# Differential attention and a mixture of experts on one core: q and k in two float32r parts, heads in 32-row bands, maxima interleaved by the parity of heads

## The chip, the cores and the metric

One core of a Trainium2 chip runs the whole kernel. The metric is the device time of an execution in microseconds. The kernel has five engines that run side by side and meet at semaphores: TensorE (PE; its weight loads are shown apart as PEld), VectorE (DVE), ScalarE (ACT), GpSimd (POOL) and SyncE (SP), which issues nearly all DMAs.

## The reference

x is 4 x 1024 x 256, normalised to xn. The output is x + attention(xn) + experts(xn), cut here to what matters:

```python
qkv = xn @ w_qkv.T; q, k, v = split(qkv)             # 16 heads; q, k: (B,N,16,2,8); v: (B,N,16,16)
a1 = softmax(q[...,0,:] @ k[...,0,:].T * 8**-0.5) @ v     # per batch and head: 1024 x 1024 scores
a2 = softmax(q[...,1,:] @ k[...,1,:].T * 8**-0.5) @ v
o = a1 - lam * a2                                    # lam: a scalar from four vectors of 8
o = rms_norm(o, sub_norm_w) * 0.2
attention = o @ w_proj.T + b_proj
# experts: 8 of them, 2 per token by the largest logits, 1024 slots each, tokens over the limit dropped
h = gelu(rows[e] @ w_gate[e]); eo[e] = h @ w_down[e] # 256 -> 1024 -> 256
experts = g1 * eo[slot1] + g2 * eo[slot2]
```

So there are 64 heads g (4 batches by 16), each with two halves s = 0, 1 (the two softmaxes), and a contraction of only 8 per half.

## The kernel before

**Precision by stacks.** q and k are wanted with nearly float32 precision from single passes of TensorE. Each is split into three bf16 parts (`split`, L798 to 808, after ScalarE's first part at L646), written to `q_stack` and `k_stack` in DRAM (L404), and read back by `load_head` (L373) so that six products of parts lie one under the other in the rows of one contraction: 6 x 8 = 48 rows (`STACK`). `Q_RUNS` and `K_RUNS` say which part goes to which rows, in 18 DMAs a head. Half s of a head stands in partitions 64 s to 64 s + 47 of a slot of `heads_qk`; there are 10 slots (`RING`), in three places: `qk_ring`, `arena_q` and what was `w_qk`.

**Maxima and scores.** The softmax needs the maximum of each query's row before the scores are formed with keys on the partitions. `smax(m)` (L1045) multiplies q by k for 128 queries and 512 keys, both halves (a pair of maxima: 2 matmuls into 2 banks), and VectorE reduces them (L866); there are 16 pairs per head. When a head's 16 are done, VectorE joins the two halves of the keys (`neg_join`, L873), GpSimd splits the negated maximum into two bf16 numbers (`neg_split`, L584, L587), VectorE turns them (`neg_turn`, L881), and eight DMAs (`neg_rows_in`, L392) write them as rows 48 and 49 of the head's q. k has two rows of ones there, written by 20 DMAs (L425). So `scores_t` (L1063), with 50 rows, gives scores minus maxima; ScalarE takes the exponential of each 128 x 512 bank (L712) and `pv` (L1075) multiplies by V with a column of ones beside its 16 columns (`VP` = 17), in float32, four outputs in the four 32-column groups of the array. The sums go through `o_raw` (ScalarE, L691), are turned (L1150, four loads of the identity), taken (L701) and scaled on GpSimd.

**Stages.** First: layer norm, V and the router's logits, then the q and k projection (L1024), two banks at a time, beside the scatter of token rows to the experts' slots by GpSimd (L507, 64 indirect DMAs). Second: 16 steps of experts, two per expert, each with 48 gate matmuls of 512 columns (L1110), 96 down matmuls of 256 columns (L1130), 8 transposes of rows (L1093) and 8 pairs of maxima in four groups of two pairs. Weights and activations there are two float32r parts. Third: `attention_step(g)` for 64 heads, 8 blocks `kt` of 128 keys. Each block issues, in TensorE's order: half of an earlier block's `pv`, a score, a pair of maxima in the order (1, 0) of the halves, a score, the other half of `pv`, a score, a pair, a score. Last: the projection of the normed output, 32 tiles.

**The order of the maxima.** It is written out by hand. The experts do the first 128 pairs (`EARLY`), heads 0 to 7. In attention every block has two slots; `takes_pair` leaves out slot 12 of each head, and slot 4 of every second one. Pairs go in the order of heads, the whole of one head before the next; `pairs_before` counts them, and `join_slot(h)` and `neg_turn_slot(h)` = join + 8 say where a head's join and turn stand in VectorE's order. Pair m may be issued when the reduction of pair m - 2 is done.

**SyncE's order.** Zeros, V (L369), the parts of q and k (L404, with a wait for each), down weights, the wait for the last parts and for the scatter, two chunks of rows (L420), weights of expert 1, the ones (L425), heads 0 to 3 with their V (L378, L382), then the steps. TensorE waits for head 0 at the first pair, after two gate groups of step 0.

**The parts' loop.** ScalarE's first part of projection n waits for the DMAs of n - 2 (two slots of parts); VectorE makes the rest (L803), the second part (L807) and the third (L808).

## Time and profile before

| | us |
|---|---|
| median of 3 runs | 1843.49 (1842.41 to 1845.02) |
| the profiled execution's own time | 1844.5 |
| its span | 1842.6 |

The page, shortened to the engines' busy time and the slices of the span:

| engine | busy us | share | instructions |
|---|---|---|---|
| TensorE matmul | 1715.9 | 93% | 15490 |
| TensorE weight load | 743.7 | 40% | 15490 |
| VectorE | 1480.5 | 80% | 1672 |
| ScalarE | 1382.7 | 75% | 2622 |
| GpSimd | 514.7 | 28% | 1012 |

In 40 slices (tenths busy; PEclk is the granted clock, 9 being full):

```profile
PE   6573899999999999999999999999999999999998
DVE  5663577777776799999999999999999999999813
ACT  4122344544454699999999999999999999999993
POOL 0376000000000045454555555451212121212140
PEclk9796899999999899999999999999999999999999
DMA  8587323321220311111111111111111111100002
```

The first four slices are the start, the next nine the experts, the rest attention and the last projection. Matmuls are pipelined, so the time from the start of one to the start of the next is what it costs, not its marked duration. A float32 matmul appears as two matmul instructions.

### The profile page before, as it was taken

The page shows a single profiled execution, that of the slowest core. Times are in us where ns is not written, and L with a number is a line of the kernel's source. Part 1 is how long each engine was busy: PE and PEld are TensorE (multiplying, and loading weights), DVE is VectorE, ACT ScalarE, POOL GpSimd, SP SyncE. Part 2 cuts the span into 40 slices and gives each one's busy share as a digit, 9 for nine tenths or more (in the row PEclk, how much of TensorE's full clock was granted, in tenths as well). Part 3 has the DMA queues.
Part 4 walks back from the last instruction along what each step waited for, and adds up shares of the span by engine and source line. Part 5 has one row for each costly group of instructions (what it writes and reads, how often), then busy time and mean ns, then how long its engine had stood idle before and what let it go on. Part 6 is the DMA issues. An engine that isn't in the chain of part 4 may idle for free.

```text
span 1842.6 us, 39524 instructions
## 1 busy us (share of the span) xinstructions
PE 1715.9 (93%) x15490; PEld 743.7 (40%) x15490; DVE 1480.5 (80%) x1672; ACT 1382.7 (75%) x2622; POOL 514.7 (28%) x1012
## 2 busy tenths in 40 slices
PE   6573899999999999999999999999999999999998
PEld 5321688888888422222222222222222222222226
DVE  5663577777776799999999999999999999999813
ACT  4122344544454699999999999999999999999993
POOL 0376000000000045454555555451212121212140
PEclk9796899999999899999999999999999999999999
DMA  8587323321220311111111111111111111100002
GB/s 290 187 247 245 92 90 98 101 92 38 79 92 24 114 34 49 34 49 34 45 39 49 36 45 38 48 35 31 24 31 24 31 25 29 26 11 5 5 1 92
DMA packets 105737, 122.36 MB, mean 66 GB/s; under 512 B 25768, under 2 KB 79656, under 8 KB 104528
## 3 DMA queue, kind: packets, MB, share of 16 engines
q1 hardware_dynamic: 99408, 103.06, 19.3%
q0 software_dynamic: 6144, 16.79, 2.9%
q8 instruction: 122, 2.00, 0.5%
q14 instruction: 63, 0.52, 0.1%
HBM read 72.77 MB, written 46.40 MB: 65 GB/s over the span
## 4 chain that ended last, share of the span: by engine, by line
PE 64%; ACT 26%; POOL 4%; issue 2%; DVE 2%; SPq 1%; DMA 1%; ACTq 0%; DVEq 0%
ACT arena_t L712 24%; PE banks L1075 18%; PE banks L1063 11%; PE banks L1130 10%; PE banks L1110 10%; PE banks L1045 8%; POOL slot_rows L507 4%; PE banks L1150 2%; ACT o_raw L691 2%; PE banks L996 2%; PE banks L1214 2%; PE banks L1093 1%; SPq L425 1%; DMA arena_x<-x_in 0%; PE banks L1007 0%
## 5 line engine op out<-in xcount | busy, mean ns | idle before, releaser
L866 DVE TENSOR_REDUCE row_half<-banks 128x2 f32<-128x1024 f32 x1024 | 1187.2, 1216 | 148.5 <-PE banks L1045 146.7
L712 ACT ACTIVATE arena_t<-banks 128x512 f32<-128x512 f32 x2048 | 1083.2, 599 | 47.0 <-PE banks L1063 21.3
L1075 PE MATMUL banks<-arena_t,v_ring 128*17 128x256 f32 x8192 | 643.4, 386 | 25.2 <-ACT o_raw L691 25.1
L1075 PEld LDWEIGHTS banks<-arena_t,v_ring 128*17 128x17 f32 x8192 | 136.3, 95 | 409.9 <-issue 242.3
L1063 PE MATMUL banks<-arena_q 50*128 50x512 bf16 x960 | 284.2, 383 | 0.0
L1063 PE MATMUL banks<-qk_ring 50*128 50x512 bf16 x896 | 266.6, 389 | 5.0 <-DVE arena_r L923 2.5
L1045 PE MATMUL banks<-arena_q 48*128 48x512 bf16 x960 | 270.9, 385 | 0.1
L1045 PE MATMUL banks<-qk_ring 48*128 48x512 bf16 x896 | 251.7, 385 | 12.1 <-DMA qk_ring<-k_stack 10.5
L676 ACT ACTIVATE arena_t<-banks 128x512 f32<-128x512 f32 x128 | 76.5, 598 | 222.7 <-PE banks L1110 214.1
L584 POOL TENSOR_TENSOR neg_parts<-row_neg,ones_bf 128x16 bf16<-128x16 f32 x64 | 16.6, 259 | 723.9 <-DVE row_neg L873 723.7
L1130 PE MATMUL banks<-w_parts,hidden_parts 128*128 128x256 f32 x1536 | 196.3, 286 | 0.0
L1130 PEld LDWEIGHTS banks<-w_parts,hidden_parts 128*128 128x128 f32 x1536 | 187.1, 192 | 13.6 <-issue 13.6
L1110 PE MATMUL banks<-rows_parts,w_parts 128*128 128x512 f32 x768 | 190.4, 401 | 2.0 <-issue 2.0
L1110 PEld LDWEIGHTS banks<-rows_parts,w_parts 128*128 128x128 f32 x768 | 143.3, 191 | 44.9 <-issue 16.4
L1063 PEld LDWEIGHTS banks<-arena_q 50*128 50x128 bf16 x960 | 63.2, 93 | 202.1 <-ACT arena_t L712 177.6
L1063 PEld LDWEIGHTS banks<-qk_ring 50*128 50x128 bf16 x896 | 61.2, 94 | 198.4 <-ACT arena_t L712 168.6
L904 DVE TENSOR_TENSOR hidden_parts<-arena_t,hidden_parts 128x512 fp32r<-128x512 f32 x128 | 86.4, 687 | 52.1 <-ACT hidden_parts L678 52.1
L519 POOL TENSOR_TENSOR inv_sum<-inv_sum,half_factor 128x16 f32<-128x16 f32 x64 | 13.8, 216 | 400.5 <-DVE inv_sum L935 400.5
L1024 PE MATMUL banks<-arena_t,w_qk 128*128 128x512 f32 x128 | 60.9, 623 | 32.6 <-DVE arena_q L803 32.6
L678 ACT CAST hidden_parts<-arena_t 128x512 fp32r<-128x512 f32 x128 | 79.4, 621 | 4.1
L646 ACT ACTIVATE arena_q<-banks 128x1024 bf16<-128x1024 f32 x16 | 16.4, 1023 | 81.6 <-DMA q_stack<-arena_q 52.2
L507 POOL DMA_INDIRECT slot_rows<-arena_x,dest_i x64 | 69.3, 1084 | 24.7 <-issue 19.2
(133 smaller groups left out, 1323.7 us busy)
## 6 DMA issues: line engine op xcount, KB each, us to landing
slot_rows<-arena_r SPq DMA_DIRECT2D x8, 1024.0 KB, 8.8
arena_r<-slot_rows SPq DMA_DIRECT2D x16, 512.0 KB, 4.6
expert_rows<-arena_r SPq DMA_DIRECT2D x16, 512.0 KB, 3.2
q_stack<-arena_q SPq DMA_DIRECT2D x24, 256.0 KB, 3.6
k_stack<-arena_q SPq DMA_DIRECT2D x24, 256.0 KB, 3.6
arena_q<-q_stack SPq DMA_DIRECT2D x360, 16.0 KB
qk_ring<-q_stack SPq DMA_DIRECT2D x336, 16.0 KB
v_heads<-arena_v SPq DMA_DIRECT2D x4, 1088.0 KB, 6.8
```

Of the source, the lines that this page charges most:

```text
L507: nc.gpsimd.indirect_dma_start(out=slot_rows, out_offset=bass.IndirectOffsetOnAxis(ap=dest_i[:, c, t:t + 1], axis=0), in_=xn[:, t, :], in_ ...
L676: nc.scalar.activation(hidden[:, LO, f, :], banks[:, f % 2, :], ACT.Gelu).then_inc(gelu_done, 1)
L678: nc.scalar.copy(hidden_parts[:, HI, f, :], hidden[:, LO, f, :]).then_inc(hidden_high, 1)
L712: nc.scalar.activation(probs[:, kt % PSLOTS, q, :], banks[:, ST_BANKS[ring_place(i) % 3], :], ACT.Exp).then_inc(exp_done, 1)
L866: nc.vector.tensor_reduce(halves[:, :, j // 2], banks[:, SMAX_PAIRS[m % 2]:SMAX_PAIRS[m % 2] + 2, :], AX.X, ALU.max, negate=True).then_inc ...
L904: nc.vector.tensor_tensor(hidden_parts[:, LO, f, :], hidden[:, LO, f, :], hidden_parts[:, HI, f, :].bitcast(F32), ALU.subtract).then_inc(h ...
L1024: mm = pe.matmul(banks[:, 2 * (n % 2) + half, :], w_qk[:, c, m * P:(m + 1) * P], xn_t[:, c, b * N + half * CH:b * N + (half + 1) * CH], st ...
L1045: mm = pe.matmul(banks[:, SMAX_PAIRS[m % 2] + s, :], heads_qk[g % RING][rows, 0, qt * P:(qt + 1) * P], heads_qk[g % RING][rows, 1, h * CH: ...
L1063: pe.matmul(banks[:, ST_BANKS[place % 3], :], heads_qk[g % RING][rows, 1, kt * P:(kt + 1) * P], heads_qk[g % RING][rows, 0, qh * CH:(qh + ...
L1075: mm = pe.matmul(banks[QUAD * q:QUAD * q + VP, OT_BANK, columns], v_ring[:, g % SLOTS, kt, :], probs[:, kt % PSLOTS, q, columns], start=(k ...
L1110: mm = pe.matmul(banks[:, f % 2, :], gate_parts[e % 2][:, w, c, f * P:(f + 1) * P], rows_parts[:, r, c, :], start=(c == 0 and i == 0), sto ...
L1130: mm = pe.matmul(down, hidden_parts[:, h, f, t * P:(t + 1) * P], down_parts[e % 2][:, w, f, :], start=(f == 0 and i == 0 and t % 2 == 0), ...
```

## The change

- q and k are split into two float32r parts (ScalarE the first, VectorE the second in one pass), kept in one DRAM tensor `qk_stack` of float32 with q's two parts beside k's two. Three slots of parts instead of two.
- Three products of parts (high x high, high x low, low x high) make 24 rows. With two rows of negated maxima that is 26; rows 26 to 31 are filled so that they add zero (q zeros, k ones). Two heads share a slot: half s of head g stands in the band of 32 partitions at 32 (2 (g mod 2) + s). Five slots hold ten heads. Each head is read by six DMAs, q and k together.
- GpSimd fills the slots with zeros and ones (`set_ones`): slot 0 at the beginning, the others after the last part has been written. The 20 DMAs of ones are gone.
- SyncE issues heads 0 and 1 ahead of its wait for the scatter.
- Maxima use 24 rows, scores all 32. The order of pairs alternates: in the experts even and odd heads by turns; in attention, while an even head is scored, pairs of odd heads are taken, and the other way round. `takes_pair` leaves out slot 12 and, in two of four heads, slot 4, but from head 46 on nothing.
- The negated maxima are two float32r parts; VectorE turns 32 x 32 blocks of float32. Joins and turns follow the rank in which heads are finished (`joins`, `rank`), and the join stands ahead of the slot's pair. `row_half` has four places instead of two.
- V's ring has 32 columns (`VB`), the last 15 zeroed once by GpSimd; the DMA of V writes 17 of 32 columns, in pieces of 68 bytes. `pv` gives 32 output partitions per group instead of 17.

```diff
-NTERM = 6
+NTERM = 3
...
-NPART = 3
-
-Q_RUNS = ((0, 1, 0), (1, 1, 0), (2, 1, 0), (3, 1, 1), (4, 1, 1), (5, 1, 2))
-K_RUNS = ((0, 3, 0), (3, 2, 0), (5, 1, 0))
-HEAD_DMAS = 2 * (len(Q_RUNS) + len(K_RUNS))
-
-
-
-HALF = 64
+NPART = 2
+
+TERM_PARTS = ((0, 2), (1, 2), (0, 3))
+HEAD_DMAS = 2 * len(TERM_PARTS)
 SROWS = STACK + NEG
+BAND = 32
+VB = 32
+FULL_FROM = 46
+PAIRS = 5
+PART_SLOTS = 3
...
-        q_stack = nc.dram_tensor("q_stack", (G, 2, NPART, HD, N), BF16, kind="Internal").ap()
-        k_stack = nc.dram_tensor("k_stack", (G, 2, NPART, HD, N), BF16, kind="Internal").ap()
+        qk_stack = nc.dram_tensor("qk_stack", (G, 2, 2 * NPART, HD, N), F32, kind="Internal").ap()
...
+        heads_qk = nc.alloc_sbuf_tensor_at("heads_qk", [P, PAIRS * 2 * N], F32R, offset=heads_at)[:, :].rearrange(
+            "p (k i n) -> p k i n", k=PAIRS, i=2)
+        parts = nc.alloc_sbuf_tensor_at("parts", [P, PART_SLOTS * 2 * N], F32R, offset=heads_at + 4 * 2 * N)[:, :].rearrange(
+            "p (s c n) -> p s c n", s=PART_SLOTS, c=NPART)
+        w_qk = nc.alloc_sbuf_tensor_at("w_qk", [P, KC * 2 * D], F32, offset=heads_at + 4 * (PAIRS * 2 * N - KC * 2 * D))[:, :].rearrange(
+            "p (k n) -> p k n", k=KC)
...
-            return j != 12 and not (j == 4 and g % 2 == 1)
-
-        pairs_before = [EARLY]
+            return g >= FULL_FROM or j != 12 and not (j == 4 and g % 4 >= 2)
+
+        pairs, pair_in_slot = [(2 * i + r % 2, r // 2) for i in range(EARLY // (4 * TB)) for r in range(4 * TB)], []
+        later = [iter([(g, j) for g in range(EARLY // (2 * TB) + parity, G, 2) for j in range(2 * TB)]) for parity in range(2)]
         for t in range(2 * TB * G):
-            pairs_before.append(min(2 * TB * G, pairs_before[t] + takes_pair(t)))
+            g = t // (2 * TB)
+            pair = (next(later[1 - g % 2], None) or g >= FULL_FROM and next(later[g % 2], None)) if takes_pair(t) else None
+            pair_in_slot.append(len(pairs) if pair else None)
+            if pair:
+                pairs.append(pair)
+        assert sorted(pairs) == [(g, j) for g in range(G) for j in range(2 * TB)]
+        last_pair = [pairs.index((g, 2 * TB - 1)) for g in range(G)]
+        joins = sorted(range(G), key=lambda h: last_pair[h])
+        rank = [joins.index(h) for h in range(G)]
...
             def load_head(g):
+                k = g // 2 % PAIRS
+                if g < RING and g % 2 == 0:
+                    sp.wait_ge(ones_set, 2 * k + 2)
                 for s in range(2):
-                    for plane, stack, runs in ((0, q_stack, Q_RUNS), (1, k_stack, K_RUNS)):
-                        for at, terms, part in runs:
-                            row = HALF * s + at * HD
-                            sp.dma_start(heads_qk[g % RING][row:row + terms * HD, plane, :],
-                                         stack[g, s, part:part + terms].rearrange("j d n -> (j d) n")).then_inc(head_in[g % RING], 16)
+                    band = BAND * (2 * (g % 2) + s)
+                    for j, (q, kk) in enumerate(TERM_PARTS):
+                        sp.dma_start(heads_qk[band + j * HD:band + (j + 1) * HD, k, :, :].bitcast(F32),
+                                     qk_stack[g, s, q:kk + 1:kk - q].rearrange("c d n -> d c n")).then_inc(head_in[g % RING], 16)
 
             def load_v(g):
-                sp.dma_start(v_ring[:, g % SLOTS].rearrange("p t w -> p (t w)"),
-                             v_heads[g].rearrange("p t w -> p (t w)")).then_inc(v_in[g % SLOTS], 16)
+                sp.dma_start(v_ring[:, g % SLOTS, :, 0:VP], v_heads[g]).then_inc(v_in[g % SLOTS], 16)
...
+            load_head(0)
+            load_head(1)
...
-            for k in range(RING):
-                for s in range(2):
-                    sp.dma_start(heads_qk[k][HALF * s + STACK:HALF * s + SROWS, 1, :], ones_bf[0:NEG, :]).then_inc(ones_in, 16)
             for g in range(SLOTS):
-                load_head(g)
+                if g >= 2:
+                    load_head(g)
...
+            def set_ones(k):
+                nc.gpsimd.memset(heads_qk[:, k, 0, :].bitcast(F32), 0.0).then_inc(ones_set, 1)
+                nc.gpsimd.memset(heads_qk[:, k, 1, :].bitcast(F32), 1.0).then_inc(ones_set, 1)
+
+            set_ones(0)
...
+            pool.wait_ge(qk_psum, 4 * B)
+            for k in range(1, PAIRS):
+                set_ones(k)
...
-                nc.vector.scalar_tensor_tensor(out=rest[:, s, :], in0=banks[:, 2 * s:2 * s + 2, :].rearrange("p a n -> p (a n)"),
-                                               scalar=SCALE if n % 4 < 2 else 1.0, in1=parts[:, s, 0, :],
-                                               op0=ALU.mult, op1=ALU.subtract).then_inc(rest_ready, 1)
-                dve.wait_ge(rest_ready, n + 1)
-                link(nc.vector.tensor_copy(parts[:, s, 1, :], rest[:, s, :]))
-                nc.vector.tensor_tensor(parts[:, s, 2, :], rest[:, s, :], parts[:, s, 1, :], ALU.subtract).then_inc(parts_ready, 1)
+                nc.vector.scalar_tensor_tensor(out=parts[:, n % PART_SLOTS, 1, :], in0=banks[:, 2 * s:2 * s + 2, :].rearrange("p a n -> p (a n)"),
+                                               scalar=SCALE if n % 4 < 2 else 1.0, in1=parts[:, n % PART_SLOTS, 0, :].bitcast(F32),
+                                               op0=ALU.mult, op1=ALU.subtract).then_inc(parts_ready, 1)
...
+            def band(g, s, rows):
+                first = BAND * (2 * (g % 2) + s)
+                return slice(first, first + rows)
...
-                    rows = slice(HALF * s, HALF * s + STACK)
-                    mm = pe.matmul(banks[:, SMAX_PAIRS[m % 2] + s, :], heads_qk[g % RING][rows, 0, qt * P:(qt + 1) * P],
-                                   heads_qk[g % RING][rows, 1, h * CH:(h + 1) * CH], start=True, stop=True)
+                    rows = band(g, s, STACK)
+                    mm = pe.matmul(banks[:, SMAX_PAIRS[m % 2] + s, :], heads_qk[rows, g // 2 % PAIRS, 0, qt * P:(qt + 1) * P],
+                                   heads_qk[rows, g // 2 % PAIRS, 1, h * CH:(h + 1) * CH], start=True, stop=True)
...
-                rows = slice(HALF * s, HALF * s + SROWS)
-                pe.matmul(banks[:, ST_BANKS[place % 3], :], heads_qk[g % RING][rows, 1, kt * P:(kt + 1) * P],
-                          heads_qk[g % RING][rows, 0, qh * CH:(qh + 1) * CH], start=True, stop=True).then_inc(st_psum, 1)
+                rows = band(g, s, BAND)
+                pe.matmul(banks[:, ST_BANKS[place % 3], :], heads_qk[rows, g // 2 % PAIRS, 1, kt * P:(kt + 1) * P],
+                          heads_qk[rows, g // 2 % PAIRS, 0, qh * CH:(qh + 1) * CH], start=True, stop=True).then_inc(st_psum, 1)
...
-                    mm = pe.matmul(banks[QUAD * q:QUAD * q + VP, OT_BANK, columns], v_ring[:, g % SLOTS, kt, :],
+                    mm = pe.matmul(banks[QUAD * q:QUAD * q + VB, OT_BANK, columns], v_ring[:, g % SLOTS, kt, :],
```

## Rows read from the trace of the kernel before

**Rows 1.** windows: us, busy and instructions by engine, granted clock, DMA share, GB/s

```profile
231.13:257.43 26.30, 26.30 (x171) 21.78 (x169) 19.21 (x24) 12.52 (x19) 1.14 (x2) 1.00 0.39 125
...
1100.00:1118.30 18.30, 17.90 (x196) 4.67 (x192) 16.89 (x18) 17.52 (x35) 9.28 (x19) 1.00 0.16 40
...
1765.00:1782.00 17.00, 16.66 (x164) 5.33 (x164) 0.25 (x1) 16.70 (x35) 2.96 (x9) 1.00 0.01 2
...
140.00:158.00 18.00, 7.12 (x16) 2.60 (x15) 12.42 (x16) 4.98 (x7) 14.09 (x13) 0.78 0.82 253
```

**Rows 2.** TensorE's timeline in attention: start us, us, what

```profile
1108.02 0.39 PE L1063 MATMUL banks<-arena_q 50*128 50x512 bf16 x2
...
1108.34 0.63 PE L1075 MATMUL banks<-arena_t,v_ring 128*17 128x256 f32 x8
...
1111.13 0.39 PE L1063 MATMUL banks<-arena_q 50*128 50x512 bf16 x1
1111.13 0.60 PE L1045 MATMUL banks<-qk_ring 48*128 48x512 bf16 x2
...
1111.36 0.38 PE L1063 MATMUL banks<-arena_q 50*128 50x512 bf16 x1
...
1111.67 0.63 PE L1075 MATMUL banks<-arena_t,v_ring 128*17 128x256 f32 x8
...
1112.23 0.39 PE L1063 MATMUL banks<-arena_q 50*128 50x512 bf16 x1
```

**Rows 3.** chain of waits, attention: start us, us, what

```profile
1097.58 0.49 ACT o_raw L691
...
1115.99 0.49 ACT o_raw L691
```

**Rows 4.** ScalarE's timeline, the last heads

```profile
1764.69 0.59 ACT L691 COPY o_raw<-banks 128x512 f32<-128x512 f32 x1
...
1781.97 0.59 ACT L691 COPY o_raw<-banks 128x512 f32<-128x512 f32 x1
```

**Rows 5.** chain of waits, in the experts

```profile
226.28 0.54 PE banks L1045 x4
...
226.82 4.31 PE banks L1110 x18
```

**Rows 6.** groups by line, weight loads: busy us, mean ns, idle before

```profile
L1063 PEld LDWEIGHTS banks<-arena_q 50*128 50x128 bf16 x960 | 63.2, 93 | 202.1 <-ACT arena_t L712 177.6 <-issue 18.4
...
L1130 PEld LDWEIGHTS banks<-w_parts,hidden_parts 128*128 128x128 f32 x1536 | 187.1, 192 | 13.6 <-issue 13.6
...
L1075 PEld LDWEIGHTS banks<-arena_t,v_ring 128*17 128x17 f32 x8192 | 136.3, 95 | 409.9 <-issue 242.3 <-ACT arena_t L712 112.2 <-ACT o_raw L691 55.0
```

**Rows 7.** timeline of weight loads, the four loads of the identity

```profile
1103.05 0.42 PEld L1150 LDWEIGHTS banks<-ident,o_raw 128*128 128x128 f32 x4 [0.42 <-ACT arena_t L712]
```

**Rows 8.** VectorE's timeline, late in attention

```profile
1691.14 4.62 DVE L866 TENSOR_REDUCE row_half<-banks 128x2 f32<-128x1024 f32 x4 [0.27 <-PE banks L1045]
...
1696.41 3.49 DVE L866 TENSOR_REDUCE row_half<-banks 128x2 f32<-128x1024 f32 x3 [0.49 <-PE banks L1045]
...
1745.02 2.54 DVE L946 RECIPROCAL arena_r<-arena_r 128x384 f32<-128x384 f32 x1
```

**Rows 9.** SyncE's queue, one head's negated maxima

```profile
1743.30 5.13 SPq L392 DMA_DIRECT2D qk_ring<-neg_blocks  x8
```

**Rows 10.** DMA issues by line: count, KB each, median us to landing

```profile
v_ring<-v_heads SPq DMA_DIRECT2D x64, 68.0 KB, 1.9
```

**Rows 11.** SyncE's queue between the parts and head 0

```profile
151.43 6.29 SPq L404 DMA_DIRECT2D k_stack<-arena_q  x6
...
184.96 2.11 SPq L378 DMA_DIRECT2D qk_ring<-q_stack  x6
```

**Rows 12.** TensorE's timeline at the start of the experts

```profile
177.58 4.51 PE L1110 MATMUL banks<-rows_parts,w_parts 128*128 128x512 f32 x12 [2.04 <-issue]
...
192.59 1.03 PE L1045 MATMUL banks<-qk_ring 48*128 48x512 bf16 x4 [10.49 <-DMA qk_ring<-k_stack]
```

More of the change, by code:

```diff
@@ L220, in build_program @@
         part1_ready = sem("part1_ready")
-        rest_ready = sem("rest_ready")
         parts_ready = sem("parts_ready")
-        parts_out = [sem(f"parts_out{i}") for i in range(2)]
+        parts_out = [sem(f"parts_out{i}") for i in range(PART_SLOTS)]
         v_psum = sem("v_psum")
@@ L338, in score_before @@
             return place if place < TURN_AT else place - 1
+        assert all(neg_turn_slot(h) + 6 <= 2 * TB * h for h in late_heads)
         block = ctx.enter_context(nc.Block())
@@ L415, in _ @@
             load_down(0, 0)
[L416 to L417 removed]
+            for k in range(PART_SLOTS):
+                sp.wait_ge(parts_out[k], 16 * NPART * len(range(k, 4 * B, PART_SLOTS)))
+            load_head(0)
+            load_head(1)
             sp.wait_ge(scattered, 16 * 2 * NT)
@@ L512, in _ @@
             split_weights(0, 0, 1, down_in, 16)
+            for k in range(PART_SLOTS):
+                pool.wait_ge(parts_out[k], 16 * NPART * len(range(k, 4 * B, PART_SLOTS)))
+            pool.wait_ge(qk_psum, 4 * B)
+            for k in range(1, PAIRS):
+                set_ones(k)
             def scale_heads(g):
```

123 lines of the change are left out of this document (62 added, 61 removed).

## The prediction

> **What bounds the kernel now.** The page's slices show TensorE marked full nearly everywhere, which for pipelined matmuls says little, so I went on by stages: the windows, the chain of waits, then the timeline of one engine at a time.
>
> The span has three stages. Up to about 177 us the chain is layer norm, routing and the scatter of rows on GpSimd. From there to about 615 the experts run, 16 steps of 26.3 us in which TensorE has no gap while ScalarE works 12.5 us of a step [rows 1]. Then come 64 heads of attention. In a head of 18.3 us TensorE is resident 17.9, ScalarE 17.5, VectorE 16.9 [rows 1]: three engines within 1.0 us. Who sets the pace is seen in the timeline of TensorE. A half block of attention is a group of four 512-column matmuls (two scores, two maxima) and eight matmuls with V. From the group's start to V's start is 1111.67 - 1111.13 = 0.54 us, from there to the next group 0.56 [rows 2]; nothing idles. A group without maxima takes 0.32 us (1108.02 to 1108.34) [rows 2]. In the chain the copies of O of two successive heads start at 1097.58 and 1115.99: 18.41 us for a head with 15 pairs of maxima [rows 3]. One pair fewer is 0.54 - 0.32 = 0.22 less at the most, and heads have 15 and 14 by turns, so I take 18.32 as the mean. Of the last two heads, which have no maxima left, the copies stand 1781.97 - 1764.69 = 17.28 us apart [rows 4], with ScalarE busy throughout: that is its floor. So TensorE holds the heads about 1.04 us above ScalarE's floor, and this is all that a faster TensorE can give there.
>
> **Part 1: the group of four in attention.** The stacks shrink from 48 (scores 50) rows in halves of 64 partitions to 24 (32) rows in bands of 32. Scores of head g lie in the bands of g's parity, the maxima come from a head of the other parity: the four matmuls of a group stand on four row bands instead of two by two on two halves. Before: 0.54 = a fixed part + two rounds of 512 columns; at 2.4 GHz a round is 0.213, and the step in start between the two rounds is 1111.36 - 1111.13 = 0.23 [rows 2]; fixed part 0.11. After, if the four overlap, there is one round. It is float32r: the experts do 18 such 512-column matmuls in 4.31 us, 0.24 each [rows 5]. The weight load costs more too: 93 ns for 128 bf16 columns, 192 ns for 128 four-byte columns [rows 6]; the load stands right behind a change of the array's division, so I charge the whole difference, 0.10. After: 0.11 + 0.10 + 0.24 = 0.45, a saving of 0.09 per group. Bounds: nothing of the load exposed, 0.35 (saves 0.19); loads one after another at the pitch of the four loads of the identity, 0.42/4 = 0.105 [rows 7], 0.45 + 3 x 0.105 = 0.77 (loses 0.23); no overlap of matmuls at all, 0.21 + 4 x 0.24 = 1.17 (loses 0.63). I take 0.45, nearest to rows 2, where matmuls of two halves start within 0.01 us.
>
> The Trainium skill ("TensorE: Matmul & The Clock Gate") speaks against the change here: in "Weight-path perf modes" it says that the fast weight load is on only with 128 weights of a type that isn't FP32. The trace agrees as far as it goes, 93 against 192 ns [rows 6]. Its Part 3 has four row tiles of 512 columns gain a measured 3.07 times, not 4; by that, an estimate, the four would take 4 x 0.24 / 3.07 = 0.31 us instead of 0.24 and the group 0.52. No row of before has four row tiles; what a group of that length means is rival 3.
>
> V is padded from 17 to 32 columns. A 17-column load takes 95 ns, a 128-column one 192 [rows 6], 0.9 ns a column: 13 ns per group of eight if exposed, 16 groups a head, 0.2 us. Between 0 and that I take 0.2, since these loads too stand behind a change of division. Slots without maxima pay the 0.10 of the slower load, 1 to 2 a head: 0.15. TensorE's head becomes 18.41 - 15 x 0.09 + 0.2 + 0.15 = 17.4 us. The exponentials don't change: 17.28. VectorE: a run of four reductions takes 4.62 us, one of three 3.49 [rows 8], so 1.13 each; 14.5 x 1.13 + 0.4 for join, turn and reciprocal = 16.8. With engines at 17.4, 17.3 and 16.8 and buffers of two pairs and three banks between them I take 17.5. Heads 0 to 45: 46 x (18.32 - 17.5) = 37.7 us saved; ends 48 (17.28) and 0.
>
> **Part 2: full slots from head 46.** By the new table every slot of heads 46 to 59 takes a pair: 16 x 1.13 + 0.4 = 18.5 us of VectorE, which then is the bound: 14 x (18.5 - 18.32) = 2.5 us lost (ends 1 and 8). In return the maxima end in head 60 (4 pairs there, none in 61), where now heads 60 and 61 have 15 and 11 and the reciprocals for the normalisation, 2.54 us on VectorE [rows 8], stand between them while TensorE waits. Without pairs nobody waits: I estimate 4 us back in head 61 and 1 in head 60 (ends 0 and 6). Against that stands a new wait. The row maxima of even heads from 46 on are turned on VectorE only 6 slots before their head begins, now 12 or more; TensorE runs one slot ahead, so 5 x 1.16 = 5.8 us remain. SyncE's eight issues take 5.13 us [rows 9]; with the 1.9 us that V's load takes from issue to landing [rows 10] the last lands after 6.5 to 7. Behind TensorE's wait stand the next maxima, and VectorE has one reduction in hand: 0.6 us lost for each of seven heads, 4 us (ends 0 and 12). Part 2: 1.5 us lost.
>
> **Part 3: experts.** 64 groups of four maxima stand among the experts' matmuls at 0.54 us each [rows 5]; successive pairs now are of an even and an odd head, so four bands again: 64 x 0.09 = 5.8 us saved (by the bounds of Part 1, 12 saved to 15 lost, and 40 lost without overlap).
>
> **Part 4: from the scatter to the second group.** Once the scatter has landed, SyncE issues 20 small copies of ones, and the first head's parts only from 184.96 [rows 11]. TensorE does 12 gate matmuls from 177.58 to 182.1, waits 10.49 us for head 0, and goes on at half clock: the next four maxima take 1.03 us [rows 12] instead of 0.54 [rows 5], as the 12 before the wait took 4.51 instead of 12 x 0.24 = 2.9. After: GpSimd fills in the ones, and heads 0 and 1 (12 issues) go out before the wait for the scatter, right behind the last write of parts, which is issued by 157.7 [rows 11]. So the 10.5 us go, and since TensorE then works on from 177.58, one of the two stretches at half clock goes as well; I estimate 2 us for it. Together 12.5 us. Nothing is late next: GpSimd's split of the down weights stands where it stood, ahead of its new fills, and head 2, which waits for a fill, isn't read before step 4.
>
> The parts: two float32r planes are 16.8 MB where three bf16 ones are 12.6. The DMA engines are 82% busy at 253 GB/s [rows 1], so 4.2 MB more are 4.2 MB / 309 GB/s = 13.5 us at the most, against one VectorE pass instead of three and a third slot. The last part goes out between 145 and 171 us; even at 171, heads 0 and 1 land at about 178, before 182. GpSimd's scatter could be held by fuller queues: 0 to 8 us, I take 0. GpSimd's fills lie in its idle time, V's loads in pieces of 68 bytes are issued three heads ahead: nothing.
>
> **Sum.** 37.7 - 1.5 + 5.8 + 12.5 = 54.5 us off the profiled span of 1842.6: 1788.1. That execution took 1844.5, 1.9 outside the span; the median of the runs is 1843.5, 0.9 above the span: 1789.
>
> **Rivals.**
> 1. *VectorE takes over.* If the coupling of reductions and TensorE leaves a head at 18.0 instead of 17.5, 23 of the 37.7 us are lost: 1812. For it: 15-pair heads need 15 x 1.13 + 0.4 = 17.4 us of VectorE. Against: the free slots let it catch up. 12%.
> 2. *Weight loads one after another* (the other side): the four-byte loads of the four bands. It decides as soon as each beyond the first costs over 0.03 us, where the group passes 0.54. At the full 0.105 the group is 0.77 and a 15-pair head 18.41 + 15 x 0.23 + 0.35 = 22.2: 60 heads lose 230 us, the experts 15, the start gives 12.5: 1843.5 + 232 = 2076; at half of that pitch about 1935. For it: four-byte loads on all rows stand one behind the other [rows 7]. Against: V's eight loads, on four column groups, take 136.3/1024 = 0.13 us together [rows 6]. 10%.
> 3. *Load and slower stream eat the overlap*: group 0.52 to 0.54, heads stay near 18.3; the full heads cost 3 to 4, the tail gives 5, the start 12.5: 1829. For it: rows 6. Against: V's groups in rows 2 show no more than 0.56 for two rounds. 8%.
> 4. The clock falls in attention because TensorE pauses. The head without maxima keeps a granted clock of 1.00 with less work than is planned here [rows 1]: 1%.
> 5. A longer scatter and late maxima cancel a small gain: no change, 2%.
>
> **Chances.** Forecast 67%, its own range 1768 to 1804 (head 17.28 to 17.8, group 0.35 to 0.50). With rival 1 and most of 3 the range is 1766 to 1838. Faster by over 0.2% 0.87, within 0.2% (about what a measurement tells from none) 0.02, slower 0.11.
>
> **What would show it.** Copies of O 17.4 to 17.6 us apart in heads 0 to 45 and 18.5 in 46 to 59; 0.45 us from a group's start to V's; no wait of TensorE at 182; expert steps of 25.9. It is wrong if the four matmuls of a group start 0.1 us apart, or if TensorE waits for reductions before head 46.

## The result, and the profile after

| | us |
|---|---|
| before, median of 10 runs | 1843.27 (1840.71 to 1845.56) |
| after, median of 10 runs | 2107.03 (2015.81 to 2176.41) |
| ratio | 1.0973, 95% interval 1.0941 to 1.1006 |
| after, profiled execution | 2094.99, span 2093.2 |

Executions of the changed kernel differ by how long TensorE is at half clock, and the ratio compares only the ones least disturbed, so it is smaller than 2107 / 1843. The forecast was 1789, and slower had 0.11. By the ratio the change makes the kernel slower by about a tenth, by the two medians by 14%. The mean granted clock was 0.89 in the shortest execution (2015.8) and 0.79 in the longest (2176.4). The profiled execution, in which all that follows is read, had 0.84 and is 250.6 us longer than that of before.

The page of after: engines, then the rows of the 40 slices that answer to those of before.

```profile
PE 1951.2 (93%) x15490; PEld 945.3 (45%) x15490; DVE 1476.9 (71%) x1640; ACT 1391.0 (66%) x2622; POOL 512.8 (25%) x1023
...
PE   6654999999998899999999999999999999999998
...
PEclk9896999999985897555599999999999866666589
```

TensorE is as full as before. What is new is the clock: slices at 5 to 8 tenths behind the experts and at the end. A granted clock of 1.00 is 2.4 GHz and one of 0.50 is 1.2 GHz, called half clock here. The windows of after (us, busy by engine, granted clock, DMA share, GB/s) take one stretch of attention at each level:

```profile
813.00:1044.00 231.00, 231.00 (x1544) 68.74 (x1544) 145.51 (x140) 145.72 (x273) 74.50 (x142) 0.50 0.15 27
...
1046.00:1640.00 594.00, 578.41 (x6048) 231.65 (x6040) 541.89 (x544) 544.86 (x1064) 208.64 (x458) 1.00 0.20 34
```

From 813 to 1044 us TensorE is resident all the time, at half of its clock, and VectorE and ScalarE are down to 63%: they wait for it. Before, 625 to 1740 us ran at 1.00:

```profile
614.50:624.50 10.00, 9.71 (x52) 2.08 (x52) 7.21 (x8) 6.47 (x12) 0.44 (x2) 0.50 1.01 317
625.00:1740.00 1115.00, 1088.52 (x11710) 285.10 (x11702) 1035.42 (x1053) 1068.54 (x2065) 392.21 (x874) 1.00 0.14 34
```

The sum is taken from ScalarE's copies of O, one a head, as in [rows 3]. After at full clock:

```profile
1342.82 0.49 ACT o_raw L712
1361.77 0.49 ACT o_raw L712
```

A head takes 18.95 us, 0.63 more than the 18.32 of before. The first copy is at 637.4 us (before 639.0): 1.6 won where 18.3 were forecast. TensorE had begun attention 8.5 us earlier than before (606.1 instead of 614.6), and the first head, at half clock, gave 6.9 of them back. The next 46 heads take 990.7 us (before 843.6): 46 x 0.63 = 29 for the longer head, 118 for half clock and waits. The last 17 take 420.0 (before 314.9): 105.1. Together 147.0 + 105.1 - 1.6 = 250.5.

**A head at full clock.** TensorE's timeline of after, in attention (start us, us, what), beside [rows 2]:

```profile
1300.71 0.50 PE L1089 MATMUL banks<-heads_qk 32*128 32x512 f32 x1
1300.72 0.50 PE L1071 MATMUL banks<-heads_qk 24*128 24x512 f32 x2
1300.72 0.49 PE L1089 MATMUL banks<-heads_qk 32*128 32x512 f32 x1
1301.15 0.64 PE L1103 MATMUL banks<-arena_t,v_ring 128*32 128x256 f32 x8
1301.72 0.49 PE L1089 MATMUL banks<-heads_qk 32*128 32x512 f32 x1
1301.72 0.50 PE L1071 MATMUL banks<-heads_qk 24*128 24x512 f32 x2
1301.96 0.50 PE L1089 MATMUL banks<-heads_qk 32*128 32x512 f32 x1
1302.38 0.64 PE L1103 MATMUL banks<-arena_t,v_ring 128*32 128x256 f32 x8
1302.95 0.50 PE L1089 MATMUL banks<-heads_qk 32*128 32x512 f32 x1
```

The four of the first group start within 0.01 us and V comes 0.44 later: the overlap and the size are as forecast (0.45). The Trainium skill ("TensorE: Matmul & The Clock Gate", Part 3) has 3.07 times for four row tiles, by which, an estimate, the group would take 0.52; the row says 0.44. But in every second group the last score starts 0.24 later and the group takes 0.66. A block is 1302.95 - 1300.71 = 2.24 us instead of 2.19. ScalarE, in its timeline, runs four exponentials and then waits for a score:

```profile
1299.07 2.06 ACT L733 ACTIVATE arena_t<-banks 128x512 f32<-128x512 f32 x4 [0.17 <-PE banks L1089]
1301.31 2.06 ACT L733 ACTIVATE arena_t<-banks 128x512 f32<-128x512 f32 x4 [0.17 <-PE banks L1089]
```

Its period is the 2.24. Score, exponential and next score go round through three banks. The exponential at 1301.31 takes 0.60 us; the late score at 1301.96 starts 0.05 behind its end; V follows 0.42 later and the next group 0.57 after that; its score takes 0.50 to its end, and 0.10 later ScalarE starts the next of its four, at 1303.55. That makes 2.24, more than the 2.06 that ScalarE needs for four. A score is marked 0.50 us instead of 0.39 [rows 2]. So the loop became the bound.

**The pauses and the clock.** TensorE's timeline, waits in brackets, after:

```profile
767.44 0.79 PE L1071 MATMUL banks<-heads_qk 24*128 24x512 f32 x2 [3.11 <-DMA heads_qk<-qk_stack]
...
811.08 0.50 PE L1071 MATMUL banks<-heads_qk 24*128 24x512 f32 x2 [1.26 <-DMA heads_qk<-qk_stack]
...
1644.84 0.64 PE L1103 MATMUL banks<-arena_t,v_ring 128*32 128x256 f32 x8 [2.11 <-DMA heads_qk<-neg_blocks]
...
1689.26 0.64 PE L1103 MATMUL banks<-arena_t,v_ring 128*32 128x256 f32 x8 [2.11 <-DMA heads_qk<-neg_blocks]
```

The granted clock fell at 765.1, 812.9, 1645.7 and 1690.1: in or within 1.8 us behind each of these pauses, and stayed down 10, 232, 14 and 72 us. The other long falls stand beside pauses too: 608.1 (75 us, behind the 2.72 us at the change of stage), 717.3 (14, at a wait of 5.79 for a head), 1792.5 (72) and 1894.9 (106), each of these two behind one more wait of 2.1 for negated maxima, which end at 1791.63 and 1894.03. Before had such pauses too:

```profile
1739.95 0.39 PE L1063 MATMUL banks<-qk_ring 50*128 50x512 bf16 x1 [2.51 <-ACT arena_t L712]
...
1749.61 0.39 PE L1045 MATMUL banks<-qk_ring 48*128 48x512 bf16 x2 [1.63 <-DVE row_half L866]
```

Its clock fell at 1740.7 and 1751.0 and was back after 3.4 us each time. So two things are new: more pauses, and a clock that doesn't come back. The pauses by line, after (groups by line, both with their idle time):

```profile
L1103 PE MATMUL banks<-arena_t,v_ring 128*32 128x256 f32 x8192 | 795.6, 467 | 28.7 <-ACT o_raw L712 19.3 <-DMA heads_qk<-neg_blocks 9.4
...
L1071 PE MATMUL banks<-heads_qk 24*128 24x512 f32 x2048 | 564.2, 576 | 15.5 <-DMA heads_qk<-qk_stack 15.5
```

15.5 us are four waits for the load of heads 11, 13, 15 and 17. With pairs taken from the other parity, the maxima of head 11 begin as soon as head 1 has left its place, which is when the load of head 11 is issued. 9.4 us are five waits for late negated maxima, four of 2.1 us and one of 0.97, at 1604.75, behind which the clock did not fall.

**The start.** The chain of waits of after: the last write of parts, then the first rows.

```profile
153.51 16.06 DMA qk_stack<-parts
...
173.74 10.15 DMA arena_r<-slot_rows
```

In the windows the DMA engines are full, against 0.82 at 253 GB/s in [rows 1]:

```profile
100.00:120.00 20.00, 15.39 (x34) 5.75 (x32) 5.11 (x5) 4.09 (x4) 15.27 (x16) 1.00 1.01 325
```

The last part landed at 169.57, and behind it SyncE issued heads 0 and 1 (4.09 us) and only then the rows. GpSimd had issued the last of the scatter at about 160. In the kernel before the rows went out at 169.59:

```profile
169.59 0.92 SPq L420 DMA_DIRECT2D arena_r<-slot_rows  x2
```

There TensorE got them at 173.57, 4.0 us after the issue; after, at 183.93, 10.2 us after it. Of the 10.4 us that the rows are late, 4.2 are the later issue and 6.2 the longer way to landing. The wait of [rows 12] did go:

```profile
183.93 1.97 PE L1121 MATMUL banks<-ident,arena_r 128*128 128x128 f32 x8 [38.28 <-DMA arena_r<-slot_rows]
...
192.57 0.51 PE L1071 MATMUL banks<-heads_qk 24*128 24x512 f32 x4
...
197.32 0.50 PE L1071 MATMUL banks<-heads_qk 24*128 24x512 f32 x4
```

The second group is at 197.32 instead of 199.90: 2.6 us of 12.5.

### The profile page after: what moved, and what is told of

It reads as the page before. It is cut to its first block, busy times and chain, and to the rows that moved or that the text cites. A ratio compares the mean times of both kernels' runs of the same rounds, so it can differ in the third digit from the quotient of the medians.

```text
span 2093.2 us, 38702 instructions
## 1 busy us (share of the span) xinstructions
PE 1951.2 (93%) x15490; PEld 945.3 (45%) x15490; DVE 1476.9 (71%) x1640; ACT 1391.0 (66%) x2622; POOL 512.8 (25%) x1023
## 4 chain that ended last, share of the span: by engine, by line
PE 85%; DMA 5%; ACT 4%; DVE 3%; SPq 2%; issue 1%; ACTq 0%; DVEq 0%
PE banks L1103 32%; PE banks L1089 26%; PE banks L1158 9%; PE banks L1138 9%; DMA qk_stack<-parts 3%; PE banks L1178 2%; ACT arena_t L733 2%; PE banks L1071 2%; SPq L400 1%; PE banks L1018 1%; PE banks L1240 1%; DVE row_half L883 1%; DMA heads_qk<-qk_stack 1%; ACT o_raw L712 1%; PE banks L1046 1%
## 5 line engine op out<-in xcount | busy, mean ns | idle before, releaser
L883 DVE TENSOR_REDUCE row_half<-banks 128x2 f32<-128x1024 f32 x1024 | 1210.2, 1219 | 321.0 <-PE banks L1071 319.6
L1103 PE MATMUL banks<-arena_t,v_ring 128*32 128x256 f32 x8192 | 795.6, 467 | 28.7 <-ACT o_raw L712 19.3
L1089 PE MATMUL banks<-heads_qk 32*128 32x512 f32 x2048 | 691.5, 586 | 4.5 <-DVE arena_r L944 2.7
L1071 PE MATMUL banks<-heads_qk 24*128 24x512 f32 x2048 | 564.2, 576 | 15.5 <-DMA heads_qk<-qk_stack 15.5
L1089 PEld LDWEIGHTS banks<-heads_qk 32*128 32x128 f32 x2048 | 289.4, 212 | 546.6 <-ACT arena_t L733 355.6
L1103 PEld LDWEIGHTS banks<-arena_t,v_ring 128*32 128x32 f32 x8192 | 175.5, 118 | 344.7 <-issue 214.3
L1071 PEld LDWEIGHTS banks<-heads_qk 24*128 24x128 f32 x2048 | 206.8, 209 | 32.8 <-DMA heads_qk<-qk_stack 17.0
L667 ACT ACTIVATE parts<-banks 128x1024 fp32r<-128x1024 f32 x16 | 16.4, 1023 | 80.6 <-DMA qk_stack<-parts 45.6
L580 POOL DMA_INDIRECT gathered<-expert_rows,slot_i x64 | 64.2, 1003 | 15.0 <-issue 10.9
L521 POOL DMA_INDIRECT slot_rows<-arena_x,dest_i x64 | 61.7, 964 | 24.0 <-issue 19.2
L956 DVE RECIPROCAL inv_sum<-o_turned_sb 128x16 f32<-128x16 f32 x64 | 15.4, 241 | 69.9 <-ACT o_turned_sb L722 69.9
```

The source lines that it names most:

```text
L580: nc.gpsimd.indirect_dma_start(out=gathered[:, t % 2, c, :], out_offset=None, in_=expert_rows, in_offset=bass.IndirectOffsetOnAxis(ap=slot ...
L883: nc.vector.tensor_reduce(halves[:, :, j // 2], banks[:, SMAX_PAIRS[m % 2]:SMAX_PAIRS[m % 2] + 2, :], AX.X, ALU.max, negate=True).then_inc ...
L1071: mm = pe.matmul(banks[:, SMAX_PAIRS[m % 2] + s, :], heads_qk[rows, g // 2 % PAIRS, 0, qt * P:(qt + 1) * P], heads_qk[rows, g // 2 % PAIRS ...
L1089: pe.matmul(banks[:, ST_BANKS[place % 3], :], heads_qk[rows, g // 2 % PAIRS, 1, kt * P:(kt + 1) * P], heads_qk[rows, g // 2 % PAIRS, 0, qh ...
L1103: mm = pe.matmul(banks[QUAD * q:QUAD * q + VB, OT_BANK, columns], v_ring[:, g % SLOTS, kt, :], probs[:, kt % PSLOTS, q, columns], start=(k ...
```

## The experiments

**Head 0 early, alone.** In the kernel before:

```diff
+            load_head(0)
             sp.wait_ge(scattered, 16 * 2 * NT)
...
-                load_head(g)
+                if g > 0:
+                    load_head(g)
```

> The kernel before with one part of the change alone: head 0's 18 DMAs go out ahead of SyncE's wait for the scatter; the ones and the other heads stay where they were. Theory: TensorE's 10.49 us wait for head 0 and one stretch at half clock go, 1843.5 - 12.5 = 1831. Rival, from the changed kernel, where TensorE got its first rows 10 us later because the DMA engines were full and 12 head loads stood ahead: rows come later by up to 6 us of issue time, 1837 to 1843.

Measured: 1831.63 (1830.35 to 1835.32), before 1843.3 beside it, ratio 0.9939 (0.9925 to 0.9953). The wait is gone and the second group stands at 188.42 instead of 199.90. So that term of Part 4 (12.5) is worth 11.7 us where the DMA engines carry no more than before.

**No pauses in attention.** A sixth place (12 heads in the ring) and full slots from head 40, in the kernel after:

```diff
-RING = 2 * 5
+RING = 2 * 6
...
-FULL_FROM = 46
-PAIRS = 5
+FULL_FROM = 40
+PAIRS = 6
```

> The changed kernel with a ring of 12 heads instead of 10 and full slots from head 40 instead of 46, so that neither the maxima of heads 11, 13, 15, 17 wait for their load (15.5 us in four waits) nor scores for late negated maxima (9.4 us in five). Four bands and float32r stay. Theory A: these pauses of TensorE drop the clock, and without them it holds 1.00 over attention: heads at 18.95 us, in all about 1870 to 1885. Theory B: what keeps the clock down is that TensorE, with four matmuls at once, streams too small a part of the time: long stretches at half clock stay, over 1980, and differ from run to run.

Measured: 1966.0 (1910.14 to 1998.44), ratio 1.0438 (1.0361 to 1.0516); profiled span 1936.5. This lies between the two ranges of the expectation. The windows:

```profile
613.00:708.00 95.00, 95.00 (x635) 27.91 (x635) 60.84 (x57) 60.28 (x113) 15.43 (x32) 0.50 0.25 64
709.00:1800.00 1091.00, 1064.52 (x11084) 427.21 (x11081) 1003.84 (x1014) 999.62 (x1947) 377.40 (x844) 1.00 0.19 31
1807.50:1878.00 70.50, 69.77 (x397) 20.37 (x397) 2.42 (x4) 45.35 (x86) 17.32 (x21) 0.50 0.00 1
```

Both kinds of waits are gone and with them every fall from 709 to 1800. What stays is half clock behind the change of stage (96 us) and behind the pause for the reciprocals at the end (72 us), and heads of 18.97 (full ones 19.2). The two longest executions, 1993.7 and 1998.4, had a mean granted clock of 0.89 against 0.94 in this one, so more time at half clock; where, no trace shows.

**Two bands instead of four.** Maxima from the parity that is being scored:

```diff
-            pair = (next(later[1 - g % 2], None) or g >= FULL_FROM and next(later[g % 2], None)) if takes_pair(t) else None
+            pair = (next(later[g % 2], None) or g >= FULL_FROM and next(later[1 - g % 2], None)) if takes_pair(t) else None
```

> The changed kernel with one index exchanged: in attention the maxima come from heads of the parity that is scored, so two rounds of two matmuls stand on the two bands of one parity, not one round on four. Loads for maxima are then 17 slots ahead and no head waits. Experts as in the changed kernel. Theory B: clock 1.00 over attention, since TensorE streams 0.24 us more per group, heads at about 21 us at full clock, in all 1990 to 2020, steady between runs. Theory A (pauses only): the same here, and it must then hold for the kernel with the ring of 12 too. If the clock falls here as well, neither overlap nor pauses explain it, but the narrow stacks themselves (24 or 32 rows).

Measured: 2872.89 (2864.46 to 2881.46), ratio 1.5585 (1.5553 to 1.5616). The clock falls at the pause of 2.72 us at the change of stage (602.2) and is down for 2225 us, although TensorE has no pause of over half a microsecond from there to 2738:

```profile
603.00:2827.00 2224.00, 2222.55 (x12284) 735.49 (x12284) 1130.46 (x1077) 1175.05 (x2177) 414.29 (x910) 0.50 0.10 19
```

So it is not too little time at work that keeps the clock low: this has more of it than any other. Both theories of the expectation had the clock at 1.00; what it named third, the narrow stacks, is left.

**The type.** q, k and the negated maxima in two bf16 parts (about 16 bits of each are kept), all else as after; then the same in two bands. Of the first one's edit:

```diff
-        qk_stack = nc.dram_tensor("qk_stack", (G, 2, 2 * NPART, HD, N), F32, kind="Internal").ap()
+        qk_stack = nc.dram_tensor("qk_stack", (G, 2, 2 * NPART, HD, N), BF16, kind="Internal").ap()
...
-        neg_blocks = sb("neg_blocks", [P, 2, QUAD], F32)
+        neg_blocks = sb("neg_blocks", [P, 2, QUAD], BF16)
```

> The changed kernel with q, k and the negated maxima in two bf16 parts instead of two float32r ones (less precise: about 16 bits of q and k), all else the same: four bands, 24 and 32 rows, same orders. Theory on the 18.95 us per head at full clock: the float32r matmul gives its result 0.11 us later (0.50 against 0.39 us marked) and the loop score, exponential, score through three banks is bound by that; with bf16 the head comes to 17.3 to 17.6 us where the clock is full. Rival: the loop is bound by the pairing of scores, not by the type: 18.5 or more. Clock, theory B: at least as much half clock as in the changed kernel; theory A: about the same as there. Start: parts of half the bytes land in 4 us and TensorE gets its rows near 174 us instead of 184.

> The kernel with two bf16 parts and, in attention, maxima from heads of the parity that is scored (two rounds on two bands), as the same-parity kernel with float32r, which ran at half clock through all of attention (2873 us). Theory C: the clock falls for float32r on narrow stacks and not for bf16: granted clock near 1.00, heads at about 18.3 to 18.6 us (group 0.54 again), in all 1835 to 1870. Theory D: it is the few rows in use (two bands of 24 to 32 rows) whatever the type: long half clock here too, over 2300.

Measured, four bands: 1824.02 (1809.39 to 1834.53), ratio 0.9889 (0.9834 to 0.9945). TensorE's timeline has a score at 0.39 again:

```profile
1301.02 0.39 PE L1089 MATMUL banks<-heads_qk 32*128 32x512 bf16 x1
1301.09 0.39 PE L1071 MATMUL banks<-heads_qk 24*128 24x512 bf16 x2
1301.11 0.38 PE L1089 MATMUL banks<-heads_qk 32*128 32x512 bf16 x1
1301.43 0.64 PE L1103 MATMUL banks<-arena_t,v_ring 128*32 128x256 f32 x8
```

In every second group the last score still starts 0.2 us late, but now ScalarE sets the pace and doesn't wait:

```profile
1042.86 11.19 ACT L733 ACTIVATE arena_t<-banks 128x512 f32<-128x512 f32 x22
```

Most heads are 17.35 to 17.65, the forecast's 17.5. The links of the loop are now 0.60, 0.05, 0.32 to V, 0.57, 0.39 and 0.10: 2.03, below the 2.06. The two that changed are the time from the late score to V, 0.10, and the length of a score, 0.11; neither alone would bring 2.24 below 2.06. The first rows are at 165.40, where 174 was expected: with half the bytes in each write of parts the start is 18.5 us earlier than after. The clock fell 13 times between 580 and 1810 us, and but for one stretch of 99 was back within 3 to 10 us. Two bands: 2636.68 (2636.11 to 2645.88), ratio 1.4305 (1.4284 to 1.4325), with the window below; only the last heads, once their maxima were done, were at full clock again.

```profile
584.00:2552.00 1968.00, 1965.86 (x11837) 367.91 (x11835) 1125.54 (x1072) 1121.49 (x2086) 402.88 (x879) 0.50 0.07 15
```

So the type sets the loop and the start; the long half clock with two bands is there in both types.

**The height alone.** The kernel before, with its bf16, its order and its two halves. First maxima and scores on 24 rows (three of six products and the subtraction of the maximum are left out), then maxima alone on 24 (three products left out of them), then maxima and scores on 34 (the last products and the subtraction left out), which don't fit a band of 32 partitions, where 24 do (comments added here):

```diff
-                    rows = slice(HALF * s, HALF * s + STACK)      # maxima
+                    rows = slice(HALF * s, HALF * s + 24)         # third kernel: 34
...
-                rows = slice(HALF * s, HALF * s + SROWS)          # scores; not in the second kernel
+                rows = slice(HALF * s, HALF * s + 24)             # third kernel: 34
```

> The kernel before with one thing changed in attention and in the experts: maxima and scores read only the first 24 of the 48 (50) rows of each half, still two by two on the halves at partitions 0 and 64, with the same number of columns and the same waits. This leaves three of the six products of parts and the subtraction of the maximum out of the result. Theory E (what keeps TensorE at half clock in attention is how few of the array's rows its matmuls use at a time: 2 x 24 in the two-band kernels, 4 x 24 or more where it recovered): the clock falls in attention for most of it, as in the two-band bf16 kernel: heads near 32 us, over 2500 us. Rival (it is something that the change brings with it: float32r, the alternating order, V padded to 32 columns, slots shared by two heads): the clock stays at 1.00 but for short stretches, and the time stays within 1% of before, 1825 to 1860. By E the recovery should come only in the last two heads.

> The kernel before with maxima on the first 24 of 48 rows of each half; scores keep their 50 rows. This leaves three of six products out of the maxima alone. A group now has 2 x 50 rows in one round and 2 x 24 in the other. Theory E gives the middle: with 48 and 100 rows by turns the clock should be lost for part of attention: 1900 to 2500 us. Rival: as before, 1825 to 1860. If the time is as before, 24-row matmuls in two halves do no harm as long as the rest is tall, and what counts is not the height of the lowest matmul.

> The kernel before with maxima and scores on the first 34 rows of each half instead of 48 and 50 (this leaves the products of the last parts and the subtraction of the maximum out of the result). The 24-row kernel differs from before in two ways: fewer rows, and matmuls small enough for a band of 32 rows where before needs a half of 64. With 34 rows they need the half, as before. Theory E (rows in use count): 34 is nearer to 24 than to 48, so the clock falls at the change of stage at 612 us and stays down for most of attention: 2300 to 2670. Rival (the division into bands of 32 counts, not the rows): the clock is back in about 10 us as before: 1835 to 1850. Something like 1860 to 2300 would say that rows count and that there is no sharp edge between.

Measured, the first two: 2669.9 (2664.75 to 2673.01), ratio 1.4483 (1.4459 to 1.4507), and 3223.78 (3223.29 to 3227.8), ratio 1.7498 (1.7469 to 1.7527). The first one's window:

```profile
614.00:2620.00 2006.00, 2005.05 (x12235) 333.55 (x12234) 1123.26 (x1077) 1166.66 (x2171) 412.97 (x908) 0.50 0.08 20
```

Nothing of the change is in this kernel but the height of the stacks: same columns, same waits, one pause of 2.5 us at the change of stage, at which before lost its clock for 10 us. This one lost it for 2010. Its numbers differ too, since the subtraction of the maximum is left out; the second kernel keeps it in the scores, and its clock collapses as well. The second was expected in the middle and is worse, for another reason, seen in TensorE's timeline:

```profile
1202.50 0.60 PE L1063 MATMUL banks<-arena_q 50*128 50x512 bf16 x1
1203.03 0.61 PE L1045 MATMUL banks<-qk_ring 24*128 24x512 bf16 x2
1203.57 0.60 PE L1063 MATMUL banks<-arena_q 50*128 50x512 bf16 x1
```

Score, pair, score start 0.53 us apart, three rounds instead of two: a matmul of 24 rows does not run beside one of 50 on the other half. So each round has 48 or 50 rows, where before has 98, and the clock is down for 2526 us. That the one makes the other fits the rest and isn't tested by itself.

The third, measured: 1910.29 (1872.62 to 1913.44, three executions; before 1842.12 beside it). In the profiled one, of 1910.29, the same pause of 2.5 us ends at 612.7, the rounds are the same, and half clock is from 614.7 to 785.4. Its slices of granted clock:

```profile
PEclk9796999999999555799999999999999999999999
```

From there heads take 18.21 and 18.39, as before. 2 x 50 and 2 x 48 rows lose the clock for 10 us, 2 x 34 for 171, 2 x 24 for 2010. The execution of 1872.62 had a mean granted clock of 0.957 against 0.935: an estimate from the two gives about 85 us there instead of 171, so the length isn't fixed, but still over the 10 of before. The expectation named 2300 at the least for the theory and 1850 at the most for the rival: both missed, and what it put down for between is what came. The division is the same at 34 and 48 rows, so rows count, without a sharp edge, and it is a matter of how long it takes to come back.

**V's padding.** V's matmuls at 17 columns again, on the kernel with the sixth place (float32r) and on the last one below (bf16):

```diff
-                    mm = pe.matmul(banks[QUAD * q:QUAD * q + VB, OT_BANK, columns], v_ring[:, g % SLOTS, kt, :],
+                    mm = pe.matmul(banks[QUAD * q:QUAD * q + VP, OT_BANK, columns], v_ring[:, g % SLOTS, kt, 0:VP],
```

> The kernel with the ring of 12 and full slots from head 40 (float32r), with V's loads and outputs at 17 columns again instead of 32; the ring of V keeps its 32-column places. If the padding matters to the clock: more or longer half clock than the 95 and 72 us there, over 2050. If it doesn't: 1935 to 2000 as there, less up to 0.3 us per head at full clock (V's eight take 0.56 instead of 0.57 to 0.58 us).

> The fastest kernel so far (two bf16 parts, 12 heads in the ring, full slots from head 43, filled tail) with V's matmuls at 17 columns instead of 32. In float32r 17 columns took 0.11 us off a head (18.96 to 18.85). The same here for 64 heads: 7 us less, 1762. Rival: heads of 17.35 to 17.5 are held by ScalarE's floor (17.28), so TensorE's 0.11 us is worth nothing: 1769, within 0.1%.

Measured: the first 1910.7 (1905.31 to 1924.87), ratio 1.0379 (1.0342 to 1.0415), with heads 0.12 us shorter (18.84) and half clock for 68 us behind the experts instead of 96; the second 1769.96 (1764.93 to 1771.05), ratio 0.9598 (0.9581 to 0.9615). The padding is worth 0.12 us a head where the loop through TensorE leads; where ScalarE does (heads 17.25 to 17.5 there) the last copy of O is 3.7 us earlier and the whole is no shorter. It does not hold the clock. In float32r the median without it is 55 us below that with it, and the shorter heads explain 8 of them; the rest goes with less time at half clock, whose length varies from execution to execution, so that what the padding does to it stays open.

**A faster kernel.** Two bf16 parts, six places, full slots from head 43; then also, in slots that have no pair left, two 24-row matmuls that nobody reads (the heart of the added function):

```diff
+                for s in (1, 0):
+                    rows = band(g + 1, s, STACK)
+                    pe.matmul(banks[:, SMAX_PAIRS[(g + 1) % 2] + s, :], heads_qk[rows, g // 2 % PAIRS, 0, 0:P],
+                              heads_qk[rows, g // 2 % PAIRS, 1, 0:CH], start=True, stop=True)
```

> The kernel with two bf16 parts, with a ring of 12 heads and full slots from head 43, so that neither head loads nor late negated maxima stop TensorE (they cost 4 us per even head from 46 on in the kernel with two bf16 parts). Heads at 17.4 to 43, 18.05 after, half clock only after the change of stage and in the last heads: 1795 to 1805.

> The same, and in the last heads, which have no maxima left, two matmuls of 24 rows in their places whose results nobody reads. If the clock stays down there because TensorE has too little to stream (heads 61 to 63 took 26 us at half clock, 17.3 at full), it comes back within about 10 us of ScalarE's table loads: 20 to 25 us less than without, 1775 to 1785. Rival: it is the pause that counts, not the load after it: no difference.

Measured: 1773.74 (1772.95 to 1794.47), ratio 0.9663 (0.9626 to 0.9701), where 1795 to 1805 was expected, and 1769.1 (1768.78 to 1772.18), ratio 0.9602 (0.959 to 0.9614). The second is 74 us faster than before. It is at full clock from 590 to 1648 us:

```profile
590.50:1648.00 1057.50, 1029.75 (x11548) 345.54 (x11546) 1038.51 (x1060) 1022.75 (x2026) 388.75 (x866) 1.00 0.12 25
```

The filling was worth 4.6 us, not 20: the clock of the kernel without it had mostly come back by itself. Without it the clock was down 10 us behind the pause in the last heads, with it 3 and 7. The spread is narrower with it, 3.4 us in five executions instead of 21.5 in six. It has fewer bits of q and k than before and after, so it is another trade, not the same kernel faster.

## Why the prediction was wrong

The profiled execution is 305 us over its forecast of 1788.1. Of these, 16.7 are there at the first copy of O, 185.7 come in the next 46 heads (forecast 46 x 17.5 = 805) and 103.6 in the last 17 (forecast 314.9 + 1.5). The longer loop is 67 of them, and the waits in attention 25; most of the rest is half clock.

1. **Bound and floor: right.** With scores that take 0.39 us, most heads are 17.35 to 17.65.
2. **Part 1, the group: right in size, wrong in what it gives.** 0.44 for 0.45, 0.43 in the experts. I priced the matmuls' time on TensorE and not their length from start to result, which is a link of the loop score, exponential, score through three banks; the dearer group is another link of it. At 0.50 and 0.42 instead of 0.39 and 0.32 they set a block of 2.24 us and a head of 18.95 instead of 17.5. 46 x 1.45 = 67 us of the miss; the type bf16 alone took it away. V's padding: 0.12 a head for 0.2.
3. **Rival 4, the clock, 1%: the step that failed.** It rested on "The head without maxima keeps a granted clock of 1.00 with less work than is planned here" [rows 1]. That head has 2 x 50 rows in the array. With 2 x 32 rows, in the kernel with the sixth place, the same heads stood at 0.50 for 72 us behind a pause of 2.73 us (1807.5 to 1878), where before was back after 3.4 us behind one of 2.51, and the kernel before with fewer rows loses its clock for 171 or 2010 us. I had looked at how long TensorE is at work; what differed was how much of the array is. The Trainium skill ("TensorE: Matmul & The Clock Gate", "What's actually happening") puts the clock down to how busy TensorE has been, and by that it would have come back in the two-band kernels, resident 99.9%; the measurements decide. After has 112 rows in the one round of a group where before has two rounds of 98, so less is done in the same time. It keeps full clock for 601 us once, until the next pause, and takes 10 to 232 us to get it back.
4. **Pauses not foreseen.** The order by parity needs the next head of the other parity as early as its place is free. I followed the late negated maxima and not the loads of heads 11 to 17: four waits, 15.5 us. The first came while the clock was down already; it fell at each of the other three, for 14, 10 and 232 us.
5. **Part 2: the late maxima** were estimated at 0.6 us each for seven heads; there are four waits of 2.1 and one of 0.97, and the four are followed by 14, 72, 72 and 106 us of half clock. The 5 us expected from the end did not come: half clock lies there (the copies of O of heads 59 to 62 are 31.45, 22.84 and 18.95 us apart).
6. **Part 3: right.** Steps of 25.9, the group at 0.43. The 8.5 us won until attention begins are these and the 2.6 of the start.
7. **Part 4:** the wait of 10.49 us is gone, as said, and the early head alone is worth 11.7. "I take 0" for the fuller queues was the error. I had bounded the extra traffic at 13.5 us and let it lie beside other work, but the loop of parts waits for its own writes (8.3 us from issue to landing instead of 3.6), heads 0 and 1 wait for the last, and the rows stand behind them in SyncE's queue: 4.2 us later out and 6.2 longer on the way. I had looked at when heads 0 and 1 land and not at the rows behind them.

**Open.** At half clock a half block of after takes 1.74 us (950.92 to 952.66), of the bf16 kernel with four bands 1.56 (1401.24 to 1402.80), for the same rows and columns. That float32r so does less in the same time would explain why it takes 68 to 96 us to regain full clock behind the experts (75 in after) where bf16 takes 7 to 10; it is argued, not shown. The length of a stretch also has chance in it: after's 14, 72, 72 and 106 us followed pauses of the same 2.1 us, and in bf16 the heads without maxima were at half clock for 99 us in one kernel and 10 in another. What ended the stretch at 1044 us is not seen in the trace.

## What to carry to other kernels

A change that puts less of the array to work (shorter stacks, fewer bands) has a price in the clock that no sum of durations shows: compare it with a stretch of the same height, not of the same busy share, and keep pauses out of such a stage, since each may cost far more than itself (here 1.26 us of waiting stood before 232 us of half clock). When a type makes an instruction longer from start to result, follow it round the loop of its buffers, even if its issue costs the same. Reordering work moves the due time of each load: list for each buffer the first reader after its release, not only the last.

## What the hardware did that was not expected

- TensorE, resident 99.9% of 2224 us, stayed at 1.2 GHz throughout, with 24 to 32 rows in each of two bands. On two halves, the same columns and waits: back at full clock after 10 us with 48 and 50 rows, 171 with 34 (one execution), 2010 with 24.
- Four float32r matmuls on four bands of 32 rows, with their loads, took 0.44 us together, where a single one among the experts' takes 0.24.
- Matmuls of 24 and of 50 rows on the two halves did not overlap: 0.53 us each at half clock, one behind the other.
- With the DMA engines at 1.01 and 325 GB/s, 512 KB took 8.3 us from issue to landing, where 256 KB took 3.6 at 0.82 and 253 GB/s; V's 68 KB in pieces of 68 bytes took 4.9 instead of 1.9.
